# GpSimd's scatters ahead of its rstd chain, gated by three exponentials, in a gated cross-attention and mixture-of-experts kernel

## The chip, the cores and the metric

The kernel runs on one core of a Trainium2 chip. The metric is the device time of one execution in microseconds; the time before is the median of three runs. TensorE (PE), VectorE (DVE), ScalarE (ACT), GpSimd (POOL) and SyncE (SP) each run their own stream of instructions in order and meet through semaphores that the kernel sets by hand.

## The reference

Two gated residual layers over x of 16 batches x 256 rows x 128 columns:

```python
x = x + tanh(g_xattn) * xattn(layernorm(x), ctx, ctx, mask)      # 16 heads of 8, 64 keys
x = x + tanh(g_ffn)   * ffn(layernorm(x))

# ffn: top-1 of 8 experts
top1 = argmax(softmax(x @ router_w + router_b))
for i in range(8):
    a, g = split(x @ w1[i] + b1[i], 2)
    out += where(top1 == i, (a * sigmoid(g)) @ w2[i] + b2[i], 0)
```

## The kernel before

**Attention.** A loop of 16 steps handles one batch (two tiles of 128 rows) per step, and every engine has its own copy of the loop. In step i, PE subtracts the maxima of batch i in PSUM (`subtract_maxima`, L1206), ACT takes four exponentials (`exps`, L604), PE multiplies them with the values (`values`, L1223), then computes the scores and the mask of batch i+1 (L1188, L1197) and turns the shifts of batch i+1 (`shifts`, L1281). ACT copies the turned shifts out (L636), and the next step's L1206 needs that copy. I call the time at which the exponentials of step i begin E(i). DVE takes row maxima (`maximum`, L838, two per step), the reciprocal of the softmax sums (L831), the product (L834), the residual and the second layernorm's statistics of batch i-1 (L845 to L859).

**GpSimd in the loop.** `rstd_2(i - 1)` (L420 to L425) makes 1/std of the second layernorm of batch i-1, which ACT's `norm2` (L613) needs; then `rstd` of the first layernorm in steps 1 to 4, `add_bias` (L395), `queries` (L401), and last the scatters (L409): each is an indirect DMA that writes one tile of 128 rows of 1,056 bytes to the place of its expert in a DRAM tensor `routed_rows`. Batches are placed in groups (0-2, 3-5, 6-8, 9-10, 11-12, 13-15); the first four groups, 22 tiles, are scattered inside the loop, two or three per step from step 6 on. `ready` counts the tiles that may be sent and `room` those that a step may send.

**ACT in the loop.** `exps(i)`, copies of logits, queries and turned tiles, `norm2(i - 1)` (L613), then `shifts(i + 1)` (L636), then `normalize_rows(i + 5)` (L534) for i + 5 below 16.

**The experts.** When all 22 tiles have landed (`scattered1`) and the first table of tiles is there (`table1_ready`, L968), SP fetches the first 14 expert tiles (L333, about one issue after the other). PE turns each (L1341), multiplies it (`up`, L1357; `down`, L1372), and GpSimd scatters the result to the output (L471). PE issues turn(0), turn(1) and then up(0). The other ten tiles of the second routing follow in the middle of this phase.

**The wait in the code.** `need(pe, ...)` and `wait_ge` wait on a semaphore's count; `p_ready` counts exponentials, four per step.

Of the kernel before, what the change touches and what calls it, by code (L numbers as in the profile page):

```python
# [24 lines left out]
def gated_xattn_moe(nc, x, ctx_in, mask, g_xattn, g_ffn, wq, bq, wk, bk, wv, bv, wo, bo,  # L25
                    router_w, router_b, w1, b1, w2, b2, out):
    B, S, D = x.shape
# [7 lines left out]
    TB = S // P  # L35
    T = B * TB
    N = B * S
    G = 4
# [23 lines left out]
    EARLY = 3  # L62
# [18 lines left out]
    with ExitStack() as stack:  # L81
# [181 lines left out]
        def streamed(b):  # L263

            return NF <= b < B
# [25 lines left out]
        def has(b):  # L291

            return 0 <= b < B
# [61 lines left out]
        def _(pool):  # L355
# [47 lines left out]
            def scatter(t):  # L403

                b = t // TB
                pool.wait_ge(pos_ready, routed_by[b] + 1)
                pool.wait_ge(h_ready, t + 1)
                pool.wait_ge(const_pool, CONSTANTS)
                pool.indirect_dma_start(  # L409
                    routed[:, :], bass.IndirectOffsetOnAxis(ap=pos[:, t:t + 1], axis=0),  # L410
                    xr[:, t, :], None, bounds_check=ROWS - 1, oob_is_err=True)\
                    .then_inc(scattered1 if t < ET else scattered, 16)
# [16 lines left out]
            add_bias(0)  # L429
            ready, sent = 0, 0  # L430
            for i in range(0, B):
                if 0 < i < B - 1:
                    rstd_2(i - 1)
                if 1 <= i <= 4:
                    rstd(3 + i)
                if has(i + 1):
                    add_bias(i + 1)
                if streamed(i + 3):
                    queries(i + 3)
                for n, (b0, b_end) in enumerate(GROUPS):  # L440
                    if place_at[n] == i and n <= EARLY:
                        ready = b_end * TB
                room = 2 if i < B - 4 else 3
                while sent < ready and room:
                    scatter(sent)
                    sent += 1
                    room -= 1
                if i == 5:
                    pool.wait_ge(w_big, W_BIG)
                    pool.wait_ge(tanh_done, 1)  # L450
                    pool.tensor_scalar(b2_g[:, :, :].rearrange("p e d -> p (e d)"),
                                       b2_g[:, :, :].rearrange("p e d -> p (e d)"), tanh_g[:, 1:2], None, ALU.mult)\
                        .then_inc(b2_ready, 1)
# [50 lines left out]
        def _(act):  # L504
# [102 lines left out]
            def norm2(b):  # L607

                par = b % 2
                act.wait_ge(rstd2_ready, 2 * b + 2)  # L610
                for k in range(TB):
                    t = TB * b + k
                    act.activation(xr[:, t, D:2 * D], xr[:, t, 0:D], ACT.Identity, bias=nmr2[:, par, k:k + 1],  # L613
                                   scale=rstd2[:, par, k:k + 1]).then_inc(h_ready, 1)
# [23 lines left out]
            for i in range(FIRST, B - 1):  # L638
                if has(i):
                    exps(i)  # L640
                if has(i - 3) and logits_at[i - 3] == i:
                    logits_out(i - 3)
                if streamed(i + 3):
                    queries_out(i + 3)
                if has(i - 2):
                    turn2_out(i - 2)
                if streamed(i + 4):
                    rows_out(i + 4)
                if has(i - 2) and logits_at[i - 2] == i:
                    logits_out(i - 2)  # L650
                if has(i - 1):
                    norm2(i - 1)
                if has(i + 1):
                    shifts(i + 1)
                if streamed(i + 5):
                    normalize_rows(i + 5)

            def weights(t):

# [56 lines left out]
        def _(dve):  # L716
# [199 lines left out]
            for i in range(FIRST, B - 1):  # L916
                if has(i - 1):
                    invert(i - 1)
                if has(i + 1):
                    maximum(i + 1, 0)  # L920
                if i == FIRST:
                    queries(1)
                    biases()
                if has(i - 1):
                    add_residual(i - 1)
                    statistics2(i - 1)
                    moments2(i - 1)
                for n, (b0, b_end) in enumerate(GROUPS):
                    if place_at[n] == i:
                        place(n)  # L930
                if has(i + 1):
                    maximum(i + 1, 1)
                if has(i + 1):
                    shift_high(i + 1)
                    shift_low(i + 1)
                if i == FIRST:
                    for h in range(1, HG):
                        keys4(1, h)
                    for h in range(HG, H2):
                        keys8(1, h)  # L940
                    output_bias()
                    statistics(3)
                if 0 <= i < 4:
                    statistics(4 + i)
                for n, (b0, b_end) in enumerate(GROUPS):
                    if choose_at[n] == i:
                        choose(n)
# [475 lines left out]
```

## Time and profile before

| what | value |
|---|---|
| median of three runs | 302.0 us (301.32 to 303.71) |
| the profiled execution's own time | 301.17 us |
| its span, first to last instruction | 299.1 us |
| PE busy | 251.4 us, 84% |
| DVE busy | 218.9 us, 73% |
| ACT busy | 151.9 us, 51% |
| POOL busy | 155.2 us, 52% |
| granted TensorE clock, mean | 0.943 |
| attention steps 0 to 15 | 26.25 to 164.98 us |
| experts | 164.98 to 299.1 us |

Busy time counts computing instructions; for a matmul the end is modelled, and for an indirect DMA of GpSimd the row covers the instruction on GpSimd, not the bytes that move afterwards. A `[0.85 <-PE ps_A L1166]` behind a row is the idle time of that engine before it and what ended it.

### The profile page before, as it was taken

What the parts mean: (1) busy time and instruction counts of PE and PEld (TensorE: products, weight loads), DVE (VectorE), ACT (ScalarE), POOL (GpSimd) and SP (SyncE); (2) the same over time, 40 slices, a digit from 0 to 9 for tenths busy, and PEclk for the clock granted to TensorE, in tenths of its full rate; (3) what the DMA queues carried; (4) which work ended last, traced back from release to release, by engine and by line L of the source; (5) the groups of instructions that cost most, each with busy time, mean ns of one, the idle gap of its engine ahead of it and who ended that gap; (6) DMA issues with size and microseconds to landing.
All of it is one profiled execution on the core that took longest, in us unless ns stands there. A gap on an engine that the chain in (4) does not pass through costs nothing.

```text
span 299.1 us, 8631 instructions
## 1 busy us (share of the span) xinstructions
PE 251.4 (84%) x2466; PEld 190.4 (64%) x2466; DVE 218.9 (73%) x611; ACT 151.9 (51%) x432; POOL 155.2 (52%) x254
## 2 busy tenths in 40 slices
PE   2795999998999888888757999919999999999960
PEld 2362445554545544444333999919999999999950
DVE  7968899988878876788776457725777777777740
ACT  1787366666455665434325676514545445445420
POOL 8532155557665544466443475483466555556540
PEclk9999899999999998899796799986999999999995
DMA  7999900000001001101023530243452222200000
GB/s 193 246 342 353 315 4 3 0 3 2 20 36 39 20 36 39 39 31 43 36 75 92 155 94 30 58 141 94 127 148 74 74 77 51 61 29 15 26 8 0
DMA packets 22381, 24.16 MB, mean 81 GB/s; under 512 B 3695, under 2 KB 19506, under 8 KB 22208
## 3 DMA queue, kind: packets, MB, share of 16 engines
q1 hardware_dynamic: 18848, 17.05, 20.0%
q0 software_dynamic: 2784, 6.43, 6.0%
q8 instruction: 22, 0.36, 0.5%
q10 hardware_dynamic: 704, 0.13, 0.2%
q14 instruction: 23, 0.19, 0.2%
HBM read 16.23 MB, written 8.91 MB: 84 GB/s over the span
## 4 chain that ended last, share of the span: by engine, by line
PE 70%; DVE 13%; issue 6%; ACT 4%; POOL 2%; another core or an unknown queue 2%; ACTq 0%; DVEq 0%; POOLq 0%
PE ps_A L1357 12%; PE ps_B L1357 12%; PE ps_O L1223 9%; PE ps_Y L1372 6%; PE ps_O L1372 6%; PE ps_Y L1234 3%; PE ps_B L1188 3%; DVE sb_inv L831 3%; DVE sb_top L838 3%; PE ps_B L1253 3%; PE ps_A L1161 2%; PE ps_B L1148 2%; PE ps_B L1341 2%; PE ps_Y L1281 2%
## 5 line engine op out<-in xcount | busy, mean ns | idle before, releaser
L471 POOL DMA_INDIRECT out_dram<-sb_early,sb_k x39 | 41.9, 1075 | 44.5 <-DVE sb_early L1033 42.8
L838 DVE TENSOR_REDUCE sb_top<-ps_A 128x16 f32<-128x1024 f32 x32 | 39.0, 1220 | 11.7 <-PE ps_A L1166 11.0
L1357 PE MATMUL ps_B<-sb_early 128*128 128x128 f32 x304 | 39.2, 285 | 6.3 <-issue 6.3
L1357 PEld LDWEIGHTS ps_B<-sb_early 128*128 128x128 f32 x304 | 37.5, 201 | 6.5 <-issue 6.5
L1357 PE MATMUL ps_A<-sb_early 128*128 128x128 f32 x320 | 40.3, 280 | 0.3 <-ACT sb_early L670 0.3
L409 POOL DMA_INDIRECT routed_rows<-sb_xr,sb_pos x32 | 33.1, 1034 | 12.9 <-issue 7.7
L1357 PEld LDWEIGHTS ps_A<-sb_early 128*128 128x128 f32 x320 | 38.3, 196 | 0.6 <-ACT sb_early L670 0.5
L677 ACT ACTIVATE sb_qT<-ps_B,sb_b1T 128x128 f32<-128x128 f32 x76 | 21.7, 369 | 27.2 <-PE ps_B L1357 27.2
L1022 DVE SCALAR_TENSOR_TENSOR sb_qT<-ps_A,sb_b1T,sb_qT 128x128 f32<-128x128 f32 x80 | 22.6, 345 | 17.2 <-remote 5.9
L677 ACT ACTIVATE sb_qT<-ps_A,sb_b1T 128x128 f32<-128x128 f32 x80 | 23.0, 368 | 24.1 <-PE ps_A L1357 24.1
L604 ACT ACTIVATE sb_pT<-ps_B 128x512 f32<-128x512 f32 x64 | 32.8, 598 | 4.0 <-PE ps_B L1206 3.6
L1011 DVE COPY sb_early<-sb_w 128x1024 f32 (+1 forms) x39 | 24.1, 618 | 12.0 <-issue 11.6
L420 POOL TENSOR_SCALAR sb_neg<-sb_mv 128x2 f32<-128x2 f32 x16 | 3.9, 246 | 55.7 <-DVE sb_mv L859 55.7
L831 DVE RECIPROCAL sb_inv<-ps_O 128x256 f32<-128x256 f32 x16 | 28.0, 1747 | 2.8 <-PE ps_O L1223 2.6
L1022 DVE SCALAR_TENSOR_TENSOR sb_qT<-ps_B,sb_b1T,sb_qT 128x128 f32<-128x128 f32 x76 | 21.4, 345 | 7.3 <-ACT sb_qT L677 6.2
L636 ACT ACTIVATE sb_sm<-ps_Y 128x256 bf16<-128x256 bf16 x16 | 6.2, 384 | 38.8 <-PE ps_Y L1281 33.1
L1372 PE MATMUL ps_O<-sb_w,sb_qT 128*128 x160 | 22.1, 283 | 0.0
L1372 PE MATMUL ps_Y<-sb_w,sb_qT 128*128 x152 | 20.3, 277 | 0.5 <-issue 0.5
L1223 PE MATMUL ps_O<-sb_pT,sb_v_one 128*32 128x256 f32 x256 | 20.6, 447 | 0.1
L613 ACT ACTIVATE sb_xr<-sb_xr,sb_nmr,sb_rstd 128x128 f32<-128x128 f32 x32 | 14.1, 487 | 12.4 <-POOL sb_nmr L425 12.4
L1372 PEld LDWEIGHTS ps_O<-sb_w,sb_qT 128*128 128x128 f32 x160 | 20.3, 199 | 0.0
L1188 PE MATMUL ps_B<-sb_qT,sb_k 32*128 32x256 f32 x256 | 18.3, 400 | 1.5 <-issue 1.2
(178 smaller groups left out, 490.0 us busy)
## 6 DMA issues: line engine op xcount, KB each, us to landing
sb_k<-routed_rows SPq DMA_DIRECT2D x39, 132.0 KB, 2.4
sb_w<-in_L_ffn_w_dram SPq DMA_DIRECT2D x4, 1024.0 KB, 10.7
sb_xr<-in_x_dram SPq DMA_DIRECT2D x4, 512.0 KB, 6.6
sb_w<-in_L_ffn_w_dram SPq DMA_DIRECT2D x4, 512.0 KB, 10.4
routed_rows<-routed_rows SPq DMA_DIRECT2D x8, 132.0 KB
routed_rows<-sb_pad_rows SPq DMA_DIRECT2D x7, 132.0 KB, 5.4
out_dram<-sb_early,sb_k POOLq DMA_INDIRECT x39, 2.7
sb_ctx_sb<-in_ctx_dram SPq DMA_DIRECT2D x1, 512.0 KB, 4.6
```

Of the source, the lines that this page charges most:

```text
L409: pool.indirect_dma_start(routed[:, :], bass.IndirectOffsetOnAxis(ap=pos[:, t:t + 1], axis=0), xr[:, t, :], None, bounds_check=ROWS - 1, o ...
L471: pool.indirect_dma_start(out_rows, bass.IndirectOffsetOnAxis(ap=fr[:, k, 2 * D:2 * D + 1].bitcast(I32), axis=0), fo[:, k, :], None, bound ...
L604: act.activation(pT[:, g, :, :].rearrange("p a s -> p (a s)"), psB[g][:, :], ACT.Exp, scale=SCALE)\
L677: act.activation(sig[:, k, f * P:(f + 1) * P], gate_bank(k)[:, f * P:(f + 1) * P], ACT.Sigmoid, bias=b1T[:, bass.ds(e, 1), FB + f:FB + f + ...
L831: dve.reciprocal(inv[:, :], psO[:, S:2 * S]).then_inc(inv_ready, 1)
L838: dve.tensor_reduce(top[:, b % 2, t, :], psA[:, :].rearrange("p (h k) -> p h k", k=C), AX.X, ALU.max).then_inc(a_max, 1)
L1011: dve.tensor_copy(w_1s[:, k, f0:], w_1[:, bass.ds(e, 1), f0:].rearrange("p o f -> p (o f)"))\
L1022: dve.scalar_tensor_tensor(out=hid[:, k, f * P:(f + 1) * P], in0=up_bank(k)[:, f * P:(f + 1) * P], scalar=b1T[:, bass.ds(e, 1), f:f + 1].r ...
L1188: pe.matmul(psB[g][:, k * S:(k + 1) * S], k4[r, b, 2 * k:2 * k + 2, :].rearrange("p h k -> p (h k)"), qT[r, b, :], start=(k == 0), stop=Fa ...
L1223: last = pe.matmul(psO[SLOT * g:SLOT * g + SLOT, c * S:(c + 1) * S], kept, pT[:, g, k, :], start=(k == 0), stop=(k == 1), tile_position=(0 ...
L1357: last = pe.matmul((up_bank, gate_bank)[c](k)[:, f * P:(f + 1) * P], w_1s[:, k, o:o + P], fxT[:, k, :], start=True, stop=True)
L1372: last = pe.matmul((psO, psY)[k][:, 0:D], hid[:, k, f * P:(f + 1) * P], w_2[:, bass.ds(e, 1), f:f + 1, :], start=(f == 0), stop=(f == FB - 1))
```

## The change

GpSimd's step begins with a wait for three exponentials of its own step and with the scatters; the rstd chain comes behind them. A group becomes ready one step later than before, and the room is 2, but 3 in steps 13 and 14. In the last step one exponential is enough, and the tiles that are left follow in the loop behind. ACT's `normalize_rows` goes ahead of `shifts`. DVE's `output_bias` and `statistics(3)` go behind the first maximum of step 0.

```diff
             for i in range(0, B):
+                for n, (b0, b_end) in enumerate(GROUPS):
+                    if place_at[n] == i - 1 and n <= EARLY:
+                        ready = b_end * TB
+                room = 3 if i in (B - 3, B - 2) else 2
+                if i < B - 1:
+                    pool.wait_ge(p_ready, G * i + 3)
+                if i == B - 1:
+                    pool.wait_ge(p_ready, G * (B - 1) + 1)
+                while sent < ready and room:
+                    scatter(sent)
+                    sent += 1
+                    room -= 1
                 if 0 < i < B - 1:
                     rstd_2(i - 1)
...
                 if streamed(i + 3):
                     queries(i + 3)
-                for n, (b0, b_end) in enumerate(GROUPS):
-                    if place_at[n] == i and n <= EARLY:
-                        ready = b_end * TB
-                room = 2 if i < B - 4 else 3
-                while sent < ready and room:
-                    scatter(sent)
-                    sent += 1
-                    room -= 1
...
                 if has(i - 1):
                     norm2(i - 1)
+                if streamed(i + 5):
+                    normalize_rows(i + 5)
                 if has(i + 1):
                     shifts(i + 1)
-                if streamed(i + 5):
-                    normalize_rows(i + 5)
...
                 if i == FIRST:
                     queries(1)
                     biases()
+                if i == 0:
+                    output_bias()
+                    statistics(3)
                 if has(i - 1):
                     add_residual(i - 1)
...
                         keys8(1, h)
-                    output_bias()
-                    statistics(3)
```

## Rows read from the trace of the kernel before

**Rows 1.** Windows, one per step: us, busy of PE, PEld, DVE, ACT, POOL, clock, DMA.
```profile
81.90:90.07 8.17, 7.48 (x90) 4.30 (x91) 6.43 (x12) 4.96 (x14) 4.66 (x9) 1.00 0.11 41
...
107.66:116.29 8.63, 7.36 (x90) 4.18 (x90) 6.30 (x12) 4.96 (x15) 4.54 (x8) 1.00 0.09 33
116.29:125.30 9.01, 8.67 (x88) 4.31 (x87) 5.64 (x16) 4.41 (x13) 4.51 (x8) 0.81 0.10 34
125.30:135.03 9.73, 7.89 (x97) 4.66 (x97) 8.23 (x18) 4.15 (x10) 5.49 (x9) 1.00 0.08 28
...
144.05:156.12 12.07, 8.11 (x86) 4.28 (x86) 8.42 (x28) 3.75 (x10) 6.11 (x9) 0.84 0.14 50
156.12:164.98 8.86, 6.72 (x49) 3.73 (x50) 5.50 (x17) 5.18 (x11) 2.74 (x7) 0.64 0.33 89
```

**Rows 2.** Timeline of step 10: start us, us, engine, line, operation, idle time before it.
```profile
109.50 0.24 POOL L420 TENSOR_SCALAR sb_neg<-sb_mv 128x2 f32<-128x2 f32 x1 [3.38 <-DVE sb_mv L859]
110.05 0.38 PE L1166 MATMUL ps_A<-sb_identb,sb_maskT 64*128 64x512 bf16 x2
107.66 2.04 ACT L604 ACTIVATE sb_pT<-ps_B 128x512 f32<-128x512 f32 x4
111.16 0.89 ACT L613 ACTIVATE sb_xr<-sb_xr,sb_nmr,sb_rstd 128x128 f32<-128x128 f32 x2 [0.47 <-POOL sb_nmr L425]
112.35 1.12 POOL L409 DMA_INDIRECT routed_rows<-sb_xr,sb_pos  x1 [0.19 <-issue]
113.78 0.99 POOL L409 DMA_INDIRECT routed_rows<-sb_xr,sb_pos  x1 [0.30 <-issue]
113.84 0.28 PE L1281 MATMUL ps_Y<-sb_identb,sb_shift 128*128 128x128 bf16 x2
115.24 0.38 ACT L636 ACTIVATE sb_sm<-ps_Y 128x256 bf16<-128x256 bf16 x1 [3.19 <-PE ps_Y L1281]
115.52 0.87 ACT L534 ACTIVATE sb_early<-sb_xr,sb_nmr,sb_rstd 128x128 f32<-128x128 f32 x2
```

**Rows 3.** Timeline of the turn from step 11 to step 12.
```profile
124.05 0.28 PE L1281 MATMUL ps_Y<-sb_identb,sb_shift 128*128 128x128 bf16 x2
124.37 0.38 ACT L636 ACTIVATE sb_sm<-ps_Y 128x256 bf16<-128x256 bf16 x1 [3.70 <-PE ps_Y L1281]
125.30 2.07 ACT L604 ACTIVATE sb_pT<-ps_B 128x512 f32<-128x512 f32 x4 [0.54 <-PE ps_B L1206]
```

**Rows 4.** Timeline of step 0, PE's second block of maxima of batch 1.
```profile
29.05 0.39 PE L1161 MATMUL ps_A<-sb_k,sb_qm 64*128 64x512 bf16 x2 [1.16 <-DVE sb_top L838]
```

**Rows 5.** Timeline of step 14 and of SP's first fetch.
```profile
149.13 1.10 POOL L409 DMA_INDIRECT routed_rows<-sb_xr,sb_pos  x1 [1.09 <-DVE sb_pos L914]
149.72 0.61 PE L1253 MATMUL ps_B<-sb_w_r,sb_h2T 128*128 128x8 f32 x4
151.25 0.18 ACT L621 ACTIVATE sb_lg_raw<-ps_B 128x16 f32<-128x16 f32 x1 [4.78 <-PE ps_B L1253]
153.12 0.98 POOL L409 DMA_INDIRECT routed_rows<-sb_xr,sb_pos  x1 [0.30 <-issue]
153.15 0.28 PE L1281 MATMUL ps_Y<-sb_identb,sb_shift 128*128 128x128 bf16 x2
155.06 0.38 ACT L636 ACTIVATE sb_sm<-ps_Y 128x256 bf16<-128x256 bf16 x1 [2.86 <-remote]
156.83 0.17 DVE L968 TENSOR_TENSOR sb_tile_row<-sb_ctx_sb,sb_qT 1x14 int32<-1x14 f32 x1
158.07 7.40 SPq L333 DMA_DIRECT2D sb_k<-routed_rows  x7
```

**Rows 6.** The fetch's line: time from issue to landing, us min/median/max.
```profile
DMA to landing us min/median/max: 1.8/2.4/3.0
```

**Rows 7.** Page, part 6: GpSimd's scatters to the output, median us from issue to landing.
```profile
out_dram<-sb_early,sb_k POOLq DMA_INDIRECT x39, 2.7
```

**Rows 8.** Window behind the longest idle time of PE, columns as in rows 1.
```profile
200.00:206.80 6.80, 5.81 (x27) 5.80 (x28) 3.29 (x10) 2.85 (x8) 3.62 (x5) 0.50 0.36 106
```

## The prediction

> **What bounds the kernel now.** I read the chain that ended last first. Up to about 60 us it alternates between DVE and PE; from there to the end of attention it is a ring that turns once per step: subtracting the maxima, exponentials, values, scores, turned shifts, ACT's copy of them, and the next subtraction. Behind attention the chain is PE alone. So the change can pay only where it shortens this ring or the passage from attention to the experts. Then I cut the trace into windows from E(i) to E(i+1) [rows 1]. Steps 7 to 10 run from 81.90 to 116.29, 34.39 us for four, each 8.2 to 8.9. Step 12 takes 9.73 and step 14 takes 12.07, although PE computes only 7.9 and 8.1 us in them. Step 13 lies between their windows and takes 9.02.
>
> The timeline of step 10 shows where the ring stands still [rows 2]. PE's L1281 ends at 113.84 + 0.28 = 114.12, yet ACT's L636, which waits for it and had been idle for 3.19 us, begins at 115.24, 1.12 later. Where no scatter is under way the same handoff takes 0.04: 124.33 to 124.37 [rows 3]. The late one lies inside GpSimd's second scatter, which runs from 113.78 to 114.77. The same is seen in step 14 twice [rows 5]: L1253 ends at 150.33 and ACT takes it at 151.25, and L1281 ends at 153.43 and ACT takes it at 155.06. I read this as notices of PE that arrive late while scatters follow each other closely. The first scatter of a pair has not been seen to do it; the second and later ones have. The reader should see that the scatters cost the ring nothing through GpSimd's own time, but through where they lie against PE's handoffs.
>
> **Part 1, scatters first, steps 7 to 10.** Four exponentials take 2.04 us and one about 0.6 [rows 2], so the third ends at E + 1.56. With 0.35 for the wait and the issue (0.19 to 0.30 stands before a scatter), the two scatters take 1.12 + 0.31 + 0.99 and end at E + 4.35. PE's L1166 ends at 110.43 = E + 2.77, inside the first scatter, so it should be on time; L1281 ends at E + 6.46, after both, so its 1.1 us of lateness goes. But the rstd chain now stands behind the scatters. It began at 109.50 = E + 1.84 and ACT's norm2 began 1.66 after it; now it begins at E + 4.4 and norm2 at E + 6.06. The two tiles of L613 and those of L534, now both ahead of L636, take 0.77 each from start to start (L534 at 115.52, exponentials at 116.29). So L636 starts at E + 6.06 + 1.54 = E + 7.6, where it now stands at 115.24 = E + 7.58. This is what the reader should see: the stall on PE's notice is replaced by one on GpSimd's chain of the same length. From L636 to the exponentials it is 0.93 [rows 3], where it is 1.05 with L534 between them. Four steps of 7.6 + 0.93 = 8.53 make 34.1 against 34.39, -0.3. From below, L1281 alone allows E + 6.8, which norm2 excludes; from above, a chain 0.3 later costs 1.2 in all. I take -0.2. Queued behind the new wait are add_bias and queries as well; both serve a later step, with most of a step in hand, and cost nothing.
>
> **Step 11.** No L534 is left from here. The clock is low for part of it, 0.81 on average [rows 1], and L1281 ends at 124.33 = E + 8.04, so norm2 does not matter. I take 0; with a full clock it would be up to -1.0.
>
> **Step 12.** It sends three scatters now and two then. L636 can start behind norm2 at E + 6.06 + 0.77 = 6.85; the ranks of group 2, just ahead of the values, may have their notice late and push DVE's second maximum, for which I add 0.5. E + 7.35 + 0.93 = 8.3 against 9.73: -1.4, between -1.9 and 0.
>
> **Step 13** sends three as before; the third ends 1.29 later than the second, so norm2 starts at E + 7.35, L636 at 8.12, the step takes 9.05 against 9.02: 0.
>
> **Step 14.** The late notices of L1253 (0.92) and L1281 (1.63) go, 2.55 in all. Norm2 as in step 13 lets L636 start at 8.12; L1281 at the same half clock ends at 153.43 - 144.05 - 0.92 = E + 8.46. So about E + 8.8 + 0.93 = 9.7 against 12.07: -2.3, between -3.0 and -1.0.
>
> **Part 2, the passage to the experts.** By the diff, six tiles go in steps 7 to 9, six in 10 to 12, three each in 13 and 14, and four are left for step 15, where all 22 had been issued by 154.10, before E(15) = 156.12 [rows 5]. SP may fetch only when the last has landed. From E(15): first exponential 0.6, wait and issue 0.3, four scatters 4.97 (149.13 to 154.10), that is E + 5.9. A scatter to the output lands 2.7 after its issue [rows 7], 1.7 behind a row of 0.99; I take 1.5: E + 7.4. SP's first fetch began at 158.07, 1.07 after the table row was complete [rows 5]: E + 8.5. Landing 2.4 [rows 6]: E + 10.9; the second tile 1.1 later, since seven issues take 7.40, and PE's up(0) stands behind turn(1): E + 12.3. Before, up(0) began at E + 8.86, the end of the last window of rows 1. So +3.4, between +2.6 (landing 1.3 and 1.8) and +4.3. What had covered the scatters, the slack of SP until 158.07, is gone; PE stands idle instead.
>
> That a scatter's row ends before its bytes move is also what the Trainium skill says (Perfetto Trace Analysis, DMA Instruction — SWDGE): the profiler's end is that of descriptor generation. By the rows' ends alone the passage would be 1.5 us cheaper; rows 7 speak for the page, so the landing stays in.
>
> **Part 3, rows and first maximum.** PE idles 1.16 us in step 0 until DVE's first maximum of batch 1 releases L1161 [rows 4]. With output_bias and statistics(3) behind it, that wait goes. L534 ahead of L636 in the very first step delays the exponentials by about 0.3. So -0.9, between -0.5 (the clock is low there) and -1.0. Steps 1 to 4 then wait for DVE in turn and keep the gain; in 5 and 6 the copy ahead of L636 may give 0.1 each: -0.1 in all.
>
> **The sum.** -0.2 + 0 - 1.4 + 0 - 2.3 + 3.4 - 0.9 - 0.1 = -1.5. The profiled execution took 301.17 us (its span is 299.1, with 2.1 around it), so 299.7. Its own time is 0.8 below the median of 302.0; a median of the new kernel may lie as much above, and I give 300.1.
>
> **The rivals.**
> Rival A, faster: the full clock is kept. If PE is not slowed in steps 11 and 14, step 11 gives 1.0 more and step 14 0.7 more, and step 12 its whole 1.9: -3.7, 297.5. For it: the low windows come where PE had been waiting for late notices. Against it: step 11's came in a row of busy steps. Chance 0.24.
>
> Rival B, the passage is dearer: PE stands idle for some 4 us behind the logits of batch 13 and then works at the low clock. After PE's longest idle time the clock was at 0.50 (1.2 GHz) for 6.8 us, with 5.8 us of matmul work in it [rows 8], half of which, 2.9, is loss; up(0) had a part of that before too, so +2.0: 302.1. Chance 0.18. The Trainium skill has it as a rule (TensorE: Matmul & The Clock Gate, Part 1): idle is the throttled state, and activity releases it. Rows 8 agree with that.
>
> Rival C, slower: the late notices move along with the scatters. If the ones of the ranks, of the values and of L1166 fall into the scatters' new place, DVE's maxima come up to 1.6 later, and the shifts behind them. It decides once L1281 ends later than E + 7.3 in steps 7 to 10, that is, at over 0.8 us of lateness. At 1.6 it costs 0.8 in each of steps 7 to 11, and the savings of steps 12 and 14 (3.7) are gone: 299.7 + 4.0 + 3.7 = 307.4; at half of that, 303.6. I put it between, at 305.5. For it: the effect is bound to scatters, not to a place. Against it: L1166 and the values end outside of the second scatter. Chance 0.20.
>
> That the change doesn't do what it says, so that the lateness stays as it is and only the passage grows, gives 299.7 + 3.7 + 0.2 = 303.6, which is C's mild half and is counted there. The forecast has 0.38.
>
> **How the numbers follow.** Below 299.0 (1% under 302.0, about what this kernel's measurements tell from no change) lie A and a small part of the forecast: 0.27. Above 305.0 lie three quarters of C and a little of B, 0.18. The rest, 0.55, is within 1%. The forecast's own range is 298.8 to 301.8. For 8 in 10 it reaches from A's 297.2 into C, to 304.8, and leaves out the tip of A and C's worse part.
>
> **What would show it.** Right: in step 10 L636 waits for GpSimd's chain through L613 and L534, not for L1281; L1281's handoff takes under 0.1; step 14 is under 10.5 us; four scatters lie behind the first exponential of step 15, and from E(15) to up(0) it is about 12.3 us with PE idle before it. Wrong: L1281 or L1253 are still taken over 0.5 us late in steps 7 to 14, or steps 7 to 10 are far from 8.5, or the first fetch is issued before E(15) + 7.5.

## The result, and the profile after

| what | before | changed |
|---|---|---|
| median of ten runs each | 302.26 us | 308.0 us (305.15 to 313.78) |
| ratio, 95% interval | 1 | 1.0169 (1.0121 to 1.0217) |
| the profiled execution | 301.17 us | 306.32 us |
| its span | 299.1 us | 304.6 us |
| mean granted clock in it | 0.943 | 0.924 |

The changed kernel is 1.7% slower, where 300.1 was forecast and 304.8 was the upper end of the range. (Medians are over all runs; the ratios leave disturbed runs out, two of four in experiments 7 and 8.) The line numbers have moved: L1281 is now L1286, L636 is L640, L604 is L608, L613 is L617, L534 is L538, L838 is L842, L831 is L835, L1161 is L1166, L1166 is L1171, L1206 is L1211, L1223 is L1228, L1253 is L1258, L1341 is L1346, L1357 is L1362. L409 and L333 stay. In experiments that add or drop lines they differ again by a few.

The windows of the changed kernel, cut like [rows 1] and with the same columns, from step 7 to the passage, without steps 11 to 13 (8.29, 8.22 and 9.53 us, all at the full clock).

```profile
81.12:90.44 9.32, 7.37 (x89) 4.19 (x90) 6.94 (x12) 4.97 (x13) 4.67 (x8) 1.00 0.08 30
90.44:101.01 10.57, 10.43 (x89) 5.66 (x90) 6.90 (x17) 5.31 (x13) 4.52 (x8) 0.68 0.08 27
101.01:110.03 9.02, 7.64 (x96) 4.45 (x97) 7.47 (x16) 4.98 (x14) 4.53 (x8) 1.00 0.09 32
110.03:119.07 9.04, 8.89 (x89) 4.68 (x90) 5.40 (x11) 5.20 (x14) 4.57 (x8) 0.81 0.09 32
...
145.11:155.95 10.84, 9.84 (x89) 5.20 (x89) 6.69 (x20) 3.90 (x11) 5.14 (x8) 0.69 0.10 37
155.95:168.79 12.84, 4.23 (x50) 2.82 (x50) 7.49 (x25) 5.38 (x11) 6.04 (x10) 0.76 0.24 76
```

Against the times of before, stretch by stretch, in microseconds:

| stretch | before | changed | difference | forecast |
|---|---|---|---|---|
| up to E(7) | 81.90 | 81.12 | -0.8 | -1.0 |
| steps 7 to 10 | 34.39 | 37.95 | +3.6 | -0.2 |
| step 11 | 9.01 | 8.29 | -0.7 | 0 |
| step 12 | 9.73 | 8.22 | -1.5 | -1.4 |
| step 13 | 9.02 | 9.53 | +0.5 | 0 |
| step 14 | 12.07 | 10.84 | -1.2 | -2.3 |
| passage, E(15) to up(0) | 8.86 | 12.84 | +4.0 | +3.4 |
| experts, behind up(0) | 134.12 | 135.80 | +1.7 | 0 |
| sum | 299.1 | 304.6 | +5.5 | -1.5 |

Step 9 ran at the full clock, so its chain is undisturbed. This is the chain of work that ended last, inside step 9 (start, us, what):

```profile
101.03 1.57 ACT sb_pT L608 x3
...
103.41 0.46 POOL routed_rows L409
...
104.84 0.99 POOL routed_rows L409
...
105.90 0.25 POOL sb_neg L420
...
107.96 0.48 ACT sb_xr L617
108.45 0.77 ACT sb_early L538 x2
```

The reader should see that the whole ring now runs through GpSimd: third exponential, scatter, scatter, rstd chain, norm2, rows, turned shifts. PE hardly stands in it. One number in it differs from the forecast: the third exponential ends at 102.60, and the scatter that waited for it begins at 103.41, 0.81 later. The timeline of the same step shows that PE had been ready:

```profile
103.41 1.12 POOL L409 DMA_INDIRECT routed_rows<-sb_xr,sb_pos  x1 [5.45 <-ACT sb_pT L608]
107.48 0.28 PE L1286 MATMUL ps_Y<-sb_identb,sb_shift 128*128 128x128 bf16 x2
107.56 0.88 ACT L617 ACTIVATE sb_xr<-sb_xr,sb_nmr,sb_rstd 128x128 f32<-128x128 f32 x2 [3.50 <-POOL sb_nmr L425]
109.12 0.36 ACT L640 ACTIVATE sb_sm<-ps_Y 128x256 bf16<-128x256 bf16 x1
```

L1286 ends at 107.76, and L640 begins at 109.12 = E + 8.11; what it waited for was ACT itself, busy with L617 and L538 since 107.56.

The passage, in the timeline that answers to [rows 5]:

```profile
157.37 1.10 POOL L409 DMA_INDIRECT routed_rows<-sb_xr,sb_pos  x1 [3.81 <-ACT sb_pT L608]
159.93 0.61 PE L1258 MATMUL ps_B<-sb_w_r,sb_h2T 128*128 128x8 f32 x4
161.36 0.98 POOL L409 DMA_INDIRECT routed_rows<-sb_xr,sb_pos  x1 [0.30 <-issue]
163.43 0.18 ACT L625 ACTIVATE sb_lg_raw<-ps_B 128x16 f32<-128x16 f32 x1 [2.84 <-remote]
164.84 7.50 SPq L333 DMA_DIRECT2D sb_k<-routed_rows  x7
167.20 0.45 PE L1346 MATMUL ps_B<-sb_ident,sb_k 128*128 128x128 f32 x1 [6.66 <-DMA sb_k<-routed_rows]
168.78 3.69 PE L1362 MATMUL ps_A<-sb_early 128*128 128x128 f32 x16
```

Four scatters lie in it, SP fetches 6.77 us later than before (164.84 against the 158.07 of [rows 5]), and PE stands idle for 6.66 us. The table row's L973 had been done at 159.02, so SP waited for the scatters alone. The late notices show here too: L1258 ends at 160.54 and ACT takes it at 163.43, 2.89 later, but nothing on the way to up(0) waits for that.

### The profile page after: what moved, and what is told of

The parts are those of the page before. It is cut to its first block, busy times and chain, and to the rows that moved or that the text cites. A ratio compares the mean times of both kernels' runs of the same rounds, so it can differ in the third digit from the quotient of the medians.

```text
span 304.6 us, 8645 instructions
## 1 busy us (share of the span) xinstructions
PE 253.1 (83%) x2466; PEld 191.5 (63%) x2466; DVE 218.1 (72%) x611; ACT 153.3 (50%) x432; POOL 154.0 (51%) x254
## 4 chain that ended last, share of the span: by engine, by line
PE 57%; DVE 14%; issue 10%; POOL 7%; ACT 6%; DMA 2%; SPq 1%; POOLq 0%; ACTq 0%; DVEq 0%
PE ps_A L1362 12%; PE ps_B L1362 12%; PE ps_Y L1377 6%; PE ps_O L1377 6%; PE ps_O L1228 4%; DVE sb_top L842 4%; POOL routed_rows L409 3%; ACT sb_pT L608 3%; DVE sb_inv L835 3%; PE ps_B L1258 2%; PE ps_B L1193 2%; PE ps_Y L1239 2%; PE ps_A L1166 2%; PE ps_B L1346 1%; DVE sb_stats L762 1%
## 5 line engine op out<-in xcount | busy, mean ns | idle before, releaser
L409 POOL DMA_INDIRECT routed_rows<-sb_xr,sb_pos x32 | 33.1, 1035 | 47.5 <-ACT sb_pT L608 36.9
L842 DVE TENSOR_REDUCE sb_top<-ps_A 128x16 f32<-128x1024 f32 x32 | 39.0, 1218 | 9.8 <-PE ps_A L1171 9.3
L1362 PE MATMUL ps_B<-sb_early 128*128 128x128 f32 x304 | 39.0, 283 | 6.3 <-issue 6.3
L1362 PE MATMUL ps_A<-sb_early 128*128 128x128 f32 x320 | 40.9, 283 | 1.6 <-issue 1.6
L1362 PEld LDWEIGHTS ps_B<-sb_early 128*128 128x128 f32 x304 | 37.1, 199 | 6.6 <-issue 6.5
L1362 PEld LDWEIGHTS ps_A<-sb_early 128*128 128x128 f32 x320 | 39.0, 199 | 1.9 <-issue 1.9
L608 ACT ACTIVATE sb_pT<-ps_B 128x512 f32<-128x512 f32 x64 | 33.1, 603 | 8.6 <-PE ps_B L1211 8.6
L681 ACT ACTIVATE sb_qT<-ps_B,sb_b1T 128x128 f32<-128x128 f32 x76 | 21.8, 369 | 28.5 <-PE ps_B L1362 26.1
L681 ACT ACTIVATE sb_qT<-ps_A,sb_b1T 128x128 f32<-128x128 f32 x80 | 23.0, 368 | 24.7 <-PE ps_A L1362 24.7
L617 ACT ACTIVATE sb_xr<-sb_xr,sb_nmr,sb_rstd 128x128 f32<-128x128 f32 x32 | 14.1, 488 | 33.6 <-POOL sb_nmr L425 33.6
L835 DVE RECIPROCAL sb_inv<-ps_O 128x256 f32<-128x256 f32 x16 | 28.0, 1747 | 4.0 <-PE ps_O L1228 2.3
L1377 PE MATMUL ps_O<-sb_w,sb_qT 128*128 x160 | 21.4, 277 | 0.0
L469 POOL TENSOR_TENSOR sb_k<-sb_k,sb_b_g 128x128 f32<-128x128 f32 x39 | 18.5, 473 | 5.2 <-DMA sb_k<-routed_rows 3.9
L1228 PE MATMUL ps_O<-sb_pT,sb_v_one 128*32 128x256 f32 x256 | 20.0, 437 | 0.1
L1377 PEld LDWEIGHTS ps_Y<-sb_w,sb_qT 128*128 128x128 f32 x152 | 18.5, 192 | 0.7 <-issue 0.7
```

Source lines behind the costliest of these rows:

```text
L409: pool.indirect_dma_start(routed[:, :], bass.IndirectOffsetOnAxis(ap=pos[:, t:t + 1], axis=0), xr[:, t, :], None, bounds_check=ROWS - 1, o ...
L608: act.activation(pT[:, g, :, :].rearrange("p a s -> p (a s)"), psB[g][:, :], ACT.Exp, scale=SCALE)\
L681: act.activation(sig[:, k, f * P:(f + 1) * P], gate_bank(k)[:, f * P:(f + 1) * P], ACT.Sigmoid, bias=b1T[:, bass.ds(e, 1), FB + f:FB + f + ...
L835: dve.reciprocal(inv[:, :], psO[:, S:2 * S]).then_inc(inv_ready, 1)
L842: dve.tensor_reduce(top[:, b % 2, t, :], psA[:, :].rearrange("p (h k) -> p h k", k=C), AX.X, ALU.max).then_inc(a_max, 1)
L1228: last = pe.matmul(psO[SLOT * g:SLOT * g + SLOT, c * S:(c + 1) * S], kept, pT[:, g, k, :], start=(k == 0), stop=(k == 1), tile_position=(0 ...
```

## The experiments

"Before" in a ratio is always the kernel before on the same chip in the same sitting. Where no other kernel is named, an edit is made to the changed kernel. The expectations, which are printed as they were recorded, call experiment 6's kernel e4 and experiment 8's the split kernel; most of them give PE's and ACT's lines with the old numbers.

### 1. The two small moves alone

Kernel before, with only `normalize_rows(i + 5)` ahead of `shifts(i + 1)`, and `output_bias()` and `statistics(3)` behind the first maximum of step 0.

> The kernel before with the two small moves alone (normalize_rows ahead of shifts, first maximum ahead of output_bias); the scatters stay where they were. If the small moves gain what the start of the changed kernel shows (E(1) 2.8 us earlier), the time is 299 to 300 us and the whole loss is the scatters'. If the moves themselves bring the low clock of step 6 and later (rival), it is 302 to 305 and half-clock windows stand in steps 5 to 8.

Measured: 302.70 against 302.61, ratio 1.0001 (0.996 to 1.0042); the profiled execution took 299.17. Step 0 indeed falls from 9.83 to 6.85 in that execution, but step 6 grows from 8.84 to 10.61, now at the low clock:

```profile
70.59:81.20 10.61, 9.03 (x96) 4.89 (x97) 8.32 (x18) 5.30 (x13) 4.95 (x9) 0.84 0.08 27
```

The changed kernel has the same pair, 6.85 in step 0 and 10.49 in step 6. What the start gains does not reach the median, as the rival had it.

### 2. The scatters' move alone

Kernel before, with only the scatter block of the diff moved and gated; rows and maximum as before.

> The kernel before with the scatters moved alone. If the scatters' move is the whole loss: 308 to 311 us, with the second half as in the changed kernel (E(15) to up(0) near 12.8 us, steps 9 and 10 near 9.0). If the loss comes from normalize_rows standing ahead of shifts behind a later norm2 (rival): 303 to 305, steps 9 and 10 near 8.4.

Measured: 304.17, ratio 1.008 (1.0048 to 1.0112). Steps 7 to 11 take 8.65, 8.33, 8.33, 8.31 and 8.21; step 14 10.65 at a low clock; the passage 12.89. This is the rival's outcome. In steps 7 to 10 the move alone is even a small gain, 33.6 us for 34.4. Moved alone the scatters cost 0.8%, the small moves alone nothing, but together they cost 1.7%: there is an interplay.

### 3. The rows alone put back

```diff
                 if has(i - 1):
                     norm2(i - 1)
-                if streamed(i + 5):
-                    normalize_rows(i + 5)
                 if has(i + 1):
                     shifts(i + 1)
+                if streamed(i + 5):
+                    normalize_rows(i + 5)
```

> The changed kernel with normalize_rows behind shifts again, as before; scatters and first maximum as changed. Theory, the rows ahead of L636 cost where norm2 is late (9.0 against 8.3 per step with scatters): L636 in steps 7 to 10 comes at E + 7.3 instead of 8.1, 0.7 less per step, and the time is 303 to 305, 3 to 4 below the changed kernel. Rival, the passage and the clock make the whole loss: no less than 306.5.

Measured: 302.88, ratio 1.004 (1.0004 to 1.0077), 1.3 points below the changed kernel's. This is the timeline of its step 10, E = 110.51:

```profile
117.01 0.88 ACT L617 ACTIVATE sb_xr<-sb_xr,sb_nmr,sb_rstd 128x128 f32<-128x128 f32 x2 [3.47 <-POOL sb_nmr L425]
117.79 0.36 ACT L640 ACTIVATE sb_sm<-ps_Y 128x256 bf16<-128x256 bf16 x1
```

norm2 comes as late as in the changed kernel (E + 6.50 against E + 6.55), but L640 now follows it at once, at E + 7.28 instead of 8.11, and the step takes 8.32 instead of 9.02. So the rows cost 0.7 us a step, and only because norm2 is late: with norm2 early, as in experiment 6, the same order on ACT costs nothing that shows.

### 4. The last four tiles sent at the end of step 14

```diff
                 if streamed(i + 3):
                     queries(i + 3)
+                if i == B - 2:
+                    ready = GROUPS[EARLY][1] * TB
+                    while sent < ready:
+                        scatter(sent)
+                        sent += 1
```

> The changed kernel, but the last four tiles go at the end of step 14 as before, not behind the first exponential of step 15. Theory passage: E(15) to up(0) falls from 12.8 to about 9 us and the experts start at a higher clock; step 14 grows by up to 2 us again; 301 to 304 us. Rival, the chain behind the scatters in steps 7 to 14 is the main loss: 305 to 307.

Measured: 305.26, ratio 1.0049 (1.0005 to 1.0092). The profiled execution took 308.85, so only stretches of it are read, not its sum. The passage:

```profile
162.90:171.68 8.78, 5.90 (x50) 3.15 (x50) 6.92 (x24) 5.20 (x11) 3.53 (x8) 0.80 0.28 83
```

The passage is 8.78, as before the change (8.86), although two of the four scatters still begin behind E(15), at E + 0.47 and E + 1.75. Step 14 takes 10.83 at a clock of 0.73, no longer than the changed kernel's 10.84. Step 10 stays at 8.97, at the full clock. The passage and the ring's length are two separate costs; against the changed kernel's ratio this one is 1.2 points lower.

### 5. One exponential instead of three

```diff
                 if i < B - 1:
-                    pool.wait_ge(p_ready, G * i + 3)
+                    pool.wait_ge(p_ready, G * i + 1)
```

> The changed kernel with the scatters waiting for one exponential of the step instead of three (G*i + 1 in place of G*i + 3). Theory (the chain is third exponential, scatters, rstd_2, norm2, rows, L640): first scatter, norm2 and L640 come 0.8 to 1.0 us earlier, so steps at the full clock are 8.0 to 8.2 instead of 9.0, and the whole is 4 to 7 us less than the changed kernel: 301 to 304. Rival (earlier scatters fall on PE's notices: L1171's would now come inside the second scatter and VectorE's L842 would start late): L842 shifts by 0.5 us or more, the steps stay at 8.8 to 9.2 and the time at 306 to 309.

Measured: 299.47, ratio 0.9906 (0.9867 to 0.9946): below the kernel before, and 2.6 points below the changed kernel's ratio. Steps 7 to 12 take 8.34, 8.00, 8.12, 8.11, 7.45 and 8.28. In step 10 (E = 104.01):

```profile
105.43 1.11 POOL L409 DMA_INDIRECT routed_rows<-sb_xr,sb_pos  x1 [2.98 <-ACT sb_pT L608]
107.08 0.38 PE L1171 MATMUL ps_A<-sb_identb,sb_maskT 64*128 64x512 bf16 x2
107.50 1.22 DVE L842 TENSOR_REDUCE sb_top<-ps_A 128x16 f32<-128x1024 f32 x1 [0.34 <-issue]
109.55 0.88 ACT L617 ACTIVATE sb_xr<-sb_xr,sb_nmr,sb_rstd 128x128 f32<-128x128 f32 x2 [1.86 <-POOL sb_nmr L425]
```

Scatter and norm2 come 1.0 us earlier against E (E + 1.42 and E + 5.54), and the step follows. The rival, in which L1171's notice gets lost in the second scatter (106.84 to 107.83), is not seen: L1171 ends at 107.46, 0.62 into that scatter, and L842 begins 0.04 later. In step 9 of the same execution, however, the ranks' L1276 ends at 99.16, 0.43 into the second scatter, and DVE takes it 1.03 later:

```profile
98.73 0.99 POOL L409 DMA_INDIRECT routed_rows<-sb_xr,sb_pos  x1 [0.30 <-issue]
98.87 0.29 PE L1276 MATMUL ps_B<-sb_onehot,sb_ones_b 128*128 128x48 bf16 x6
100.19 0.21 DVE L910 TENSOR_TENSOR sb_slot<-ps_B,sb_region 128x48 f32<-128x48 f32 x1 [1.59 <-PE ps_B L1276]
```

So some notices inside a second scatter are late and others are not. The total, 301 to 304 expected, fell by more than five steps of one microsecond; the mean clock of the profiled execution was 0.957, so a part of that is clock.

### 6. The rstd chain ahead of the scatters again

```diff
             for i in range(0, B):
+                if 0 < i < B - 1:
+                    rstd_2(i - 1)
...
-                if i < B - 1:
-                    pool.wait_ge(p_ready, G * i + 3)
...
-                if 0 < i < B - 1:
-                    rstd_2(i - 1)
```

The scatters then stand behind rstd_2 but ahead of add_bias and queries, and the tiles are still handed out one step later.

> The changed kernel, but in every step rstd_2 goes ahead of the scatters, which follow it at once, still ahead of add_bias and queries; no wait for three exponentials. Norm2 should start near E + 3.6 again. If the chain was the loss of steps 7 to 10, these fall from 9.0-9.3 to about 8.3 where the clock is full and the kernel gains 2 to 4 us against the changed one: 303 to 305, the passage kept at 12.8. If PE's late notices come back because the second scatter now ends near E + 6.1 (rival), L636 starts at E + 6.8 or later and the gain is under 1 us.

Measured: 300.33, ratio 0.9929 (0.9897 to 0.9961), with a passage of 12.94 and 136.6 behind it. Steps 7 to 11 take 7.7 to 8.5, and the time is below the 303 to 305 expected. The late notices are back, as the rival has it; in step 9 (E = 96.88, its L1284 is the old L1281 and its L638 the old L636):

```profile
101.55 1.12 POOL L409 DMA_INDIRECT routed_rows<-sb_xr,sb_pos  x1 [0.64 <-ACT sb_xr L615]
102.97 0.98 POOL L409 DMA_INDIRECT routed_rows<-sb_xr,sb_pos  x1 [0.30 <-issue]
103.35 0.29 PE L1284 MATMUL ps_Y<-sb_identb,sb_shift 128*128 128x128 bf16 x2
104.50 0.38 ACT L638 ACTIVATE sb_sm<-ps_Y 128x256 bf16<-128x256 bf16 x1 [1.92 <-PE ps_Y L1284]
```

PE's matmul ends at 103.64, inside the second scatter, and ACT takes it 0.86 later.

### 7. The same, tiles handed out as before

To experiment 6's kernel:

```diff
-                    if place_at[n] == i - 1 and n <= EARLY:
+                    if place_at[n] == i and n <= EARLY:
                         ready = b_end * TB
-                room = 3 if i in (B - 3, B - 2) else 2
-                if i == B - 1:
-                    pool.wait_ge(p_ready, G * (B - 1) + 1)
+                room = 2 if i < B - 4 else 3
```

> The kernel before with both small moves, and with its own rule of which tiles a step sends, but the scatters stand right behind rstd_2, ahead of add_bias and queries. Theory passage: with all 22 tiles out in step 14 the passage falls back to about 9 us from 12.9, step 14 grows from 10.0 to 11 or 12; 296.5 to 299 us, the fastest so far. Rival: the late notices in step 14 and the clock give back all of it, 300 to 301.

Measured: 300.48 in four runs, ratio 0.9868 (0.9795 to 0.994). The ratio overlaps experiment 6's: the two are not told apart. The passage is 7.94 instead of 12.94. Step 12, which sends three in a row here and two there, takes 9.75 instead of 8.59, both at the full clock. Step 13 takes 9.97 instead of 8.79, but at a clock of 0.66, and both kernels send three in it, so that difference is the clock's.

### 8. The second scatter held until L1286 has given notice

To experiment 6's kernel:

```diff
+                first = True
                 while sent < ready and room:
+                    if not first and i < B - 1:
+                        pool.wait_ge(shift_psum, i + 2)
                     scatter(sent)
+                    first = False
```

> The kernel of e4 (chain first, tiles by the changed rule), but the second and third scatter of a step wait for the notice of that step's L1281. Theory, PE's notices are late only while a scatter follows another: L1281 is taken within 0.1 us of its end in steps 7 to 13, steps 7 to 11 near 7.5 to 7.8 us at the full clock, 1.5 to 3 us less than e4. Rival, each scatter delays the next notice: L1281 is late by about 1 us all the same, or the lateness goes to L1211 behind it; no gain against e4 (300.3).

Measured: 296.52 in four runs, ratio 0.972 (0.9654 to 0.9786). The same number of scatters goes out, one at a time. In step 9 (E = 101.23; L1288 and L642 are the old L1281 and L636):

```profile
106.45 1.13 POOL L409 DMA_INDIRECT routed_rows<-sb_xr,sb_pos  x1 [0.64 <-ACT sb_xr L619]
108.06 0.29 PE L1288 MATMUL ps_Y<-sb_identb,sb_shift 128*128 128x128 bf16 x2
108.38 0.38 ACT L642 ACTIVATE sb_sm<-ps_Y 128x256 bf16<-128x256 bf16 x1 [0.89 <-PE ps_Y L1288]
109.16 0.98 POOL L409 DMA_INDIRECT routed_rows<-sb_xr,sb_pos  x1 [1.58 <-PE ps_Y L1288]
```

The notice arrives 0.03 after the matmul's end, and within 0.05 in every step from 7 to 14, which take 7.45, 7.45, 8.08, 7.45, 7.45, 7.85, 6.86 and 8.19. In the code only the distance between the scatters, and with it the place of GpSimd's work behind the held one, differ from experiment 6. Steps 7 to 13 ran at the full clock in both executions and take 52.59 us here, 57.98 there. These 5.4 us, 1.8% of the kernel, are the price of the late notices in one execution of each, and the passage gives 1.4 of it back (14.32 for 12.94, with five scatters in it instead of four).

One thing this pair of kernels leaves open: L1288 now ends outside of any scatter. Whether a scatter that no other follows would delay a notice is seen in experiment 9.

### 9. The early scatter kept, only the second held

```diff
-                while sent < ready and room:
-                    scatter(sent)
...
-                if 0 < i < B - 1:
-                    rstd_2(i - 1)
+                if i < B - 1:
+                    if sent < ready and room:
+                        scatter(sent)
...
+                    if 0 < i:
+                        rstd_2(i - 1)
+                    if sent < ready and room:
+                        pool.wait_ge(shift_psum, i + 2)
+                while sent < ready and room:
+                    scatter(sent)
```

> The changed kernel with its wait for three exponentials and its first scatter of each step where the change put them, ahead of rstd_2; only the second and third scatter of a step now come behind rstd_2 and wait for PE's notice of that step's L1286. Theory (a lone scatter is harmless, and what hurts in the changed kernel is that two scatters stand ahead of the chain): the first scatter starts at E + 2.4 and takes 1.1, L420 comes at about E + 3.7, norm2 at E + 5.4, L640 at E + 6.9, so steps 7 to 10 take 7.6 to 8.0 at full clock, L1286 is taken 0.04 after its end, and the second scatter starts behind it; passage about 14.3 as in the split kernel; 297 to 300 us. Rival (any scatter at that place delays PE's notices of L1171 or L1228, and with them DVE's L842): steps of 8.5 and more, L842 starting 0.5 us or more behind L1171, 302 to 306 us.

Measured: 294.97 in four runs, ratio 0.9767 (0.9667 to 0.9867), not told apart from experiment 8. Steps 8 to 10 took 7.63, 7.86 and 7.61, all at the full clock. The wait for three exponentials and a scatter ahead of the rstd chain are still there. In steps 8 to 10 norm2 begins at E + 5.1 to 5.2. So the first scatter's place is not what makes the changed kernel slow; the second scatter ahead of the chain is. The rival is not seen either. In steps 8, 10 and 11 PE's second block of maxima (L1178 here) ends inside the first scatter, and DVE takes it 0.04 later each time; step 8:

```profile
92.66 1.02 POOL L409 DMA_INDIRECT routed_rows<-sb_xr,sb_pos  x1 [0.85 <-ACT sb_pT L615]
92.69 0.38 PE L1178 MATMUL ps_A<-sb_identb,sb_maskT 64*128 64x512 bf16 x2
93.11 1.23 DVE L849 TENSOR_REDUCE sb_top<-ps_A 128x16 f32<-128x1024 f32 x1 [0.94 <-PE ps_A L1178]
```

### 10. Matmuls in PE's idle time

To experiment 6's kernel, ahead of turn(0):

```diff
+            pe.wait_ge(a_max, TB * B)
+            for _ in range(36):
+                pe.matmul(psA[:, 0:P], w_o[:, :], ident[:, :], start=True, stop=True)
             turn(0)
```

> The kernel of e4 with 36 matmuls of 128x128 that nobody reads, between PE's last product of attention and its first turn of an expert tile, about 4 us at the full clock; the result is unchanged. Theory, the idle passage brings the low clock: the 10 us of half clock from the passage on shrink to 3.4 or less, and the experts end 2 to 3 us earlier, 297.5 to 298.5. Rival, the low clock comes anyway or the extra matmuls delay turn(0): 300 to 302.

Measured: 302.48, ratio 0.9991 (0.9943 to 1.0039). The 36 took 8.4 us, not the expected 4. With 18 instead of 36:

> The kernel with rstd_2 ahead of the scatters, and 18 matmuls whose results nobody reads between the last L1286 and turn(0), where PE stands idle. 36 of them took 8.36 us and overran the idle time by 2.5, and the time from up(0) to the end fell by 2.5 us. Theory (the experts begin at half clock because PE was idle before): 18 take about 4.2 us, end before turn(0) can start, the passage stays at 12.9 to 13.0 and the rest of the kernel is 134 to 134.8 instead of 136.6, so about 298 against 300.3 without them. Rival (half the work is not enough to keep the clock, or the idle time behind it lowers it again): the rest stays at 136 to 137 and the time at 300 to 301.

Measured: 299.17, ratio 0.9902 (0.9862 to 0.9942). The first 10 us behind up(0), in this order: experiment 6, with 36, with 18 (one fence each, columns as in [rows 1]):

```profile
162.09:172.09 10.00, 10.00 (x67) 10.00 (x66) 4.55 (x16) 6.49 (x21) 4.82 (x9) 0.71 0.52 138
```

```profile
165.18:175.18 10.00, 10.00 (x88) 9.82 (x88) 6.23 (x22) 7.97 (x25) 4.11 (x8) 1.00 0.50 130
```

```profile
161.71:171.71 10.00, 10.00 (x76) 10.00 (x76) 5.63 (x20) 7.07 (x23) 5.47 (x9) 0.83 0.50 140
```

From up(0) to the end it took 136.6, 134.1 and 135.1 us. With PE at work until turn(0) the experts begin at the full clock and the matmuls seen in 10 us rise from 67 to 88. The difference arises at once: PE's third turn of an expert tile begins 6.80 us behind up(0) in experiment 6, 4.09 with 36 and 5.72 with 18. So in that kernel the low clock ahead of the experts costs about 2.5 us, and work in the idle time prevents it. It is one execution of each, and experiment 6's is at the high end: behind a passage of the same length experiment 2 had a clock of 0.82 in those 10 us, and 135.4 us to the end. But 36 matmuls delay turn(0) by as much (the passage is 15.41 instead of 12.94), and 18 give back 1.5 us, with a total that its interval does not tell from experiment 6. The expected full recovery with 18 was a miss.

### 11. Spaced scatters with the tiles handed out as before

Experiment 8's edit and experiment 7's together.

> The kernel with rstd_2 ahead of the scatters and the second and third scatter of a step held until PE has given notice of that step's L1286 (the split kernel), now with the tiles handed out by the rule of before instead of by ready and three exponentials: one or two tiles of step 15 more are gone before the last step. Theory (two independent costs: late notices, and the number of tiles left for the passage): the steps 7 to 11 stay near 7.5 as in the split kernel, step 14 becomes longer than its 8.2 because it carries more scatters, and the passage falls from 14.3 to 8 to 9; net 2 to 5 us less than the split kernel's 296.5: 292 to 295. Rival (what the passage loses comes back wholly in step 14, or in a lower clock when the experts begin): 296 to 298.

Measured: 290.88 in six runs (289.40 to 296.78), ratio 0.9642 (0.9604 to 0.968), the fastest of all and below the 292 to 295 expected. Step 10 and the passage:

```profile
104.05:111.50 7.45, 7.35 (x89) 4.24 (x90) 6.25 (x12) 5.08 (x14) 4.57 (x9) 1.00 0.11 39
141.77:151.95 10.18, 4.39 (x49) 2.81 (x50) 8.02 (x25) 4.95 (x11) 5.44 (x9) 0.84 0.25 75
```

The ring is PE's own work again (7.35 of 7.45 us in step 10). Step 14 takes 8.12, no longer than the split kernel's 8.19. The passage is 10.18, not the 8 to 9 expected, with two scatters in it and one just ahead of it, against the split kernel's 14.32 with five in it and one just ahead.

## Why the prediction was wrong

The forecast had the sign wrong. By its own steps:

**Late notices (the premise): right in the main.** L1286 is taken 0.04 to 0.1 after its end in the changed kernel wherever ACT is free, and experiments 6 and 8 show the cause. But "the first scatter of a pair has not been seen to do it" was not so in the trace of before. In its step 12 L1281 ends at 132.45, inside the first of three scatters (131.38 to 132.50), and ACT, idle for 2.39, takes it 1.02 later, behind the start of the second:

```profile
131.38 1.12 POOL L409 DMA_INDIRECT routed_rows<-sb_xr,sb_pos  x1 [0.19 <-issue]
132.16 0.29 PE L1281 MATMUL ps_Y<-sb_identb,sb_shift 128*128 128x128 bf16 x2
133.47 0.39 ACT L636 ACTIVATE sb_sm<-ps_Y 128x256 bf16<-128x256 bf16 x1 [2.39 <-PE ps_Y L1281]
```

What is harmless is a scatter that no other follows at once (experiment 9). Some lateness did move along, as rival C has it: L1228's in step 13 (its matmuls end at 139.64, DVE's reciprocal begins at 142.32) and L1258's in the passage. But the ring waited for GpSimd's chain there, or PE for SP's fetch, and in steps 7 to 10 L1286 was never what L640 waited for at full clock. C's mechanism is real and did not decide in the loop.

**Steps 7 to 10, "With 0.35 for the wait and the issue": the step that failed.** This term was taken from the 0.19 to 0.30 that stands between scatters that wait for nothing. A scatter that waits for a semaphore begins 0.81 after the exponential's end in step 9 above, and 0.81 after L1288's end in experiment 8. The number could have been read before: the first scatter of [rows 5] begins at 149.13 and had waited for DVE's L914, which ends at 148.31, 0.82 earlier.

```profile
148.12 0.19 DVE L914 TENSOR_REDUCE sb_pos<-sb_slot 128x4 int32<-128x32 f32 x1
```

All behind it is 0.49 later: norm2 at E + 6.55 instead of 6.06, L640 at E + 8.11 instead of 7.6, the step 9.02 instead of 8.53. Every other link of the sum measured as worked out (0.78 and 0.77 for the two pairs on ACT, 0.91 to the exponentials). The forecast bounded this chain with "0.3 later costs 1.2 in all"; the measured excess is 4 x 0.49 = 2.0, and it recurs in step 13 (+0.5) and in the passage (first scatter at E + 1.42 where 0.9 was assumed), 3.0 in all. With this term at its measured size the same sum gives 302.7 for the profiled execution instead of 299.7, a loss of 1.5 instead of a gain of 1.5. That turns the sign, but it does not give the 306.3 measured; what is left is told under the clock and the experts. The rows ahead of L640 were rightly in the chain, but the sum compared the whole with before and did not price the rows' move by itself, which experiment 3 puts at 0.7 per step. Without the rows' move the change costs 0.4% instead of 1.7%.

**The clock: a missing term.** Step 8 ran at 0.68 and took 10.57, 1.5 more than step 9. Step 6 lost 1.65 at 0.84. Inside the loop the prediction let the clock be only as it had been, or better (rival A). The start shows it best: E(1) came 2.8 us earlier, not 0.9, because the low clock that the kernel before had in step 0 was absent, and 2.1 of the 2.8 were gone again by the end of step 6. Where such a stretch falls moves even where the code does not: the kernels of experiments 6 and 10 are the same up to the passage, and step 6 took 8.94 at a clock of 1.00 in experiment 6's execution and 10.42 at 0.84 in that with 18 matmuls. So a single execution of a kernel does not price its clock; over twelve executions of the changed kernel the mean clock ran from 0.896 to 0.932, and the time from 313.78 to 305.15 with it.

**Step 11 and step 12: right in size.** Step 12 gave -1.5 for -1.4. Step 11 had the full clock and no rows: -0.7, where the forecast took 0 and allowed up to -1.0.

**Step 14: half.** The late notices of L1258 and L1286 went: ACT takes L1286 at 155.03, 0.04 after its end. But PE worked at 0.69, and L1286 ended at E + 9.88 instead of 8.46. In experiment 3, with a step 14 of 9.99, the same order of work is seen nearer to the forecast's 9.7.

**The passage: right in mechanism, +4.0 for +3.4.** Fetch at E + 8.89 instead of 8.5, 2.50 behind the last scatter's end instead of 2.57. The difference is again the 0.5 of the first wait. That SP can fetch only 2.5 us behind the last scatter's row agrees with the Trainium skill (Perfetto Trace Analysis, DMA Instruction — SWDGE): the row's end is not the landing.

**The experts: a missing term, +1.7, and not rival B's mechanism in the main.** Rival B has +2.0 for it, from the low clock behind PE's idle time. The first 16 matmuls of up(0) do take 3.69 us where they took 2.96. But the kernel before had a low clock there as well; these are the 10 us behind up(0), before and changed (one fence each, columns as in [rows 1]):

```profile
164.98:174.98 10.00, 10.00 (x76) 10.00 (x76) 5.70 (x20) 7.19 (x24) 4.64 (x8) 0.83 0.54 144
```

```profile
168.79:178.79 10.00, 10.00 (x74) 10.00 (x74) 4.88 (x18) 7.06 (x23) 4.91 (x9) 0.80 0.51 138
```

From 6 us behind up(0) on PE is only 0.26 later than before. Another 0.8 comes at once, 15 us behind up(0), where PE had stood idle for 0.29 and now does for 1.11:

```profile
179.67 0.99 POOL L409 DMA_INDIRECT routed_rows<-sb_xr,sb_pos  x1 [0.30 <-issue]
182.14 1.14 ACT L681 ACTIVATE sb_qT<-ps_B,sb_b1T 128x128 f32<-128x128 f32 x4 [2.43 <-remote]
183.50 2.05 PE L1362 MATMUL ps_A<-sb_early 128*128 128x128 f32 x16 [1.11 <-issue]
```

The matmuls whose result ACT's L681 takes end at 180.28, inside the second scatter of a pair, and L681 begins 1.86 later, and with it the copy that PE's next L1362 needs. At the same place of the kernel before it was 0.59 (176.22 and 176.81). So this part is one more late notice, which the forecast's premise covers, but which it did not look for behind the passage; the trace shows it, and no run isolates it. The other 0.6 was not traced. So B's size came near by luck. Experiment 10 shows that PE's idle time can cost 2.5 us, in a kernel whose clock behind up(0) was 0.71; that agrees with the Trainium skill's rule that idle is the throttled state (TensorE: Matmul & The Clock Gate, Part 1), but it is not what made most of the 1.7 here.

**Part 3: right for the profiled execution up to E(7) (-0.8 for -1.0), wrong for the median.** Experiment 1 shows no gain, 1.0001.

In numbers, from -1.5 to +5.5 are 7.0 us: the wait's size 3.0 (steps 7 to 10, 13, passage); the clock in steps 8 and 14 some 1.5 and 1.1; the experts 1.7; the rest, in steps 7, 11 and the start, nearly cancels. The chain (experiments 3, 5 and 9) and the passage (experiment 4) have experiments of their own. The clock in the loop has none: what sets when it falls stays open, as no run here held everything else fixed and moved that alone.

## What to carry to other kernels

When a link moves behind a semaphore wait on another engine, take its delay from a row in which that instruction really waited, not from rows in which it followed its predecessor; half a microsecond in a ring is paid once per turn. Two moves that are each free in a ring can cost together when one makes a chain late and the other lengthens just that chain, so cost every move again on the chain as it will be. And if bunched scatters delay other engines' handoffs, spread them before moving them as a bunch (experiment 11, which also has the two small moves and the chain first, is 3.6% below the kernel before), and leave few for the end, where a transfer must wait for them.

## What the hardware showed that was not expected

- PE's notices are seen late only where one indirect scatter closely follows another. A notice inside a single one is taken 0.04 after its end (experiment 9); in experiment 6 the second of a pair makes it 0.86 late in step 9; among four in the passage L1258 is 2.89 late. Yet L1171 was on time 0.62 us into a second scatter, where L1276 had been 1.03 late 0.43 into one a step earlier (experiment 5). What picks the late ones stays open.
- A scatter that waits for a semaphore begins 0.81 after the work that it waits for, with ACT as well as with PE in front (0.82 with DVE); ACT's copy of the turned shifts begins 0.04 after PE's matmul. Between two scatters in a row stand 0.30, and behind rstd_2's last instruction 0.64 (experiments 6 and 8).
- The low clock follows no single edit inside the loop, but the fastest kernel shows less of it than the changed one: the mean over an execution is 0.930 to 0.961 in its six, 0.896 to 0.932 in the changed kernel's twelve, and 0.925 to 0.952 in twenty of the kernel before beside the fastest. Part of each ratio above can therefore be clock.
